# A gated graph network step on one core: the adjacency product as seven block products

## The diff under test

The 1024x1024 by 1024x256 product of a turn is cut in 2x2 blocks and formed from seven block products in place of eight (Strassen's scheme in Winograd's form), 12 matmuls each (`block_products`), in every turn but the first; the first keeps the direct aggregate. Sums of adjacency blocks (S1 to S4) are built and split once, in the first turn; sums of node blocks (T1 to T4) every turn, and their sums after the products (C11, C22, C12) pass through a buffer `held`. SBUF has one home (`STREAM`) for the blocks A11 and A22, of 2 MB each with both parts: they are saved to DRAM in the first turn, and in each later turn A22 is reloaded after the first product and A11 after the seventh. The `z` gate stays in PSUM, `h_hi` moves from VectorE to ScalarE, the rows of a finished batch are scaled and stored by GpSimd, and several buffers are shared (`rbuf` serves as `blocks`, `x_res` also as the first exchange buffer, `agg` holds r*h after its last read).

```diff
+        adj_ops = sb("adj_ops", [P, 2, 2, KC, CHUNKS, CH], F32R)
...
+        adj_sums = sb("adj_sums", [P, KT, CHUNKS, CH], F32R)
...
+        saved = [nc.dram_tensor(f"saved_{q}", [P, 2, KC, CH], F32, kind="Internal").ap() for q in ("A11", "A22")]
...
+            sp.dma_start(saved[0], whole_home(STREAM)).then_inc(s_A11, DMA)
+            sp.dma_start(saved[1], whole_home(S4)).then_inc(s_A22, DMA)
...
+                    sp.wait_ge(s_A22, DMA)
+                    sp.wait_ge(s_P[1], g)
+                    sp.dma_start(whole_home(STREAM), saved[1]).then_inc(s_A22, DMA)
...
+                    sp.wait_ge(s_prep, EXCHANGE * (g + 2))
+                    load_x_res(n)
+                if prepare and not first:
+                    sp.wait_ge(s_P[4], g)
+                    sp.dma_start(whole_home(STREAM), saved[0]).then_inc(s_A11, DMA)
...
+            def normalise_and_store(n):
                 rows(n, slice(0, KT))
-            pool.wait_ge(s_out, B - 1)
+                pool.wait_ge(s_shift, n + 1)
+                for k in range(KT):
+                    row = nc.gpsimd.tensor_scalar(x_res[:, k, :], x_res[:, k, :], rstd[:, k:k + 1], shift[:, k:k + 1],
+                                                  ALU.mult, ALU.add)
+                row.then_inc(s_out, 1)
+                pool.wait_ge(s_out, n + 1)
+                pool.dma_start(out[n, :, :].rearrange("(k p) d -> p k d", p=P), x_res[:]).then_inc(s_stored, DMA)
+                pool.wait_ge(s_stored, DMA * (n + 1))
+                nc.gpsimd.memset(large_home[:], 0.0).then_inc(s_res_free, 1)
...
+            def block_product(ps, m, hi, lo, adds=False):
+                node = tiles[:, TILE[m]]
+                for k in range(KC):
+                    cols = slice(k * P, (k + 1) * P)
+                    for n, (low, mov) in enumerate(((0, hi), (1, hi), (0, lo))):
+                        last = nc.tensor.matmul(ps, node[:, low, cols], mov[:, k, :], start=not adds and k == n == 0,
+                                                stop=k == KC - 1 and n == 2, skip_group_check=adds)
+                return last
...
                 if j >= 4:
                     pe.wait_ge(s_adj_lo, 2 * (j - 1 if j >= 6 else 4))
+                    pe.wait_ge(s_adj_f, 2 * (j - 2 if j >= 6 else j - 3))
...
+                def block_products():
+                    pe.wait_ge(s_cand, nth4(g - 1, 0, 0))
+                    pe.wait_ge(s_A11, DMA * g)
+                    pe.wait_ge(s_op_lo["B11"], g)
+                    block_product(X, "B11", home(STREAM, 0), home(STREAM, 1)).then_inc(s_P[1], 1)
+                    pe.wait_ge(s_cand, nth4(g - 1, 0, 1))
+                    pe.wait_ge(s_op_lo["B21"], g)
+                    block_product(Z, "B21", home(A12, 0), home(A12, 1)).then_inc(s_P[2], 1)
+                    pe.wait_ge(s_S_lo, 4)
+                    pe.wait_ge(s_held1, g)
+                    pe.wait_ge(s_op_lo["T2"], g)
+                    block_product(X, "T2", S2_hi, S2_lo, adds=True).then_inc(s_P[6], 1)
+                    pe.wait_ge(s_cand, nth4(g - 1, 1, 0))
+                    pe.wait_ge(s_op_lo["T1"], g)
+                    block_product(Y, "T1", S1_hi, S1_lo).then_inc(s_P[5], 1)
+                    pe.wait_ge(s_held2, g)
+                    pe.wait_ge(s_op_lo["T3"], g)
+                    block_product(X, "T3", home(S3, 0), home(S3, 1), adds=True).then_inc(s_P[7], 1)
+                    pe.wait_ge(s_held5, g)
+                    pe.wait_ge(s_op_lo["B22"], g)
+                    block_product(Y, "B22", home(S4, 0), home(S4, 1), adds=True).then_inc(s_P[3], 1)
+                    pe.wait_ge(s_C22, g)
+                    pe.wait_ge(s_A22, DMA * (g + 1))
+                    pe.wait_ge(s_op_lo["T4"], g)
+                    block_product(X, "T4", home(STREAM, 0), home(STREAM, 1), adds=True).then_inc(s_P[4], 1)
...
+                def do_R(c):
+                    pe.wait_ge(s_h_lo, nth(g, c))
+                    pe.wait_ge(s_step, nth(g - 1, c))
+                    product(slot[2 + c], weight("u3"), halves(moving(c, 0), moving(c, 1)), closes=False
+                            ).then_inc(s_S, 1)
+                    pe.wait_ge(s_C_lo[c][0], g + 1)
+                    pe.wait_ge(s_C_lo[c][1], g + 1)
+                    product(slot[2 + c], weight("w4"), aggregate(c), opens=False).then_inc(s_R, 1)
...
-                do_Z(0)
+                    block_products()
+                    for c in range(CHUNKS):
+                        do_R(c)
                 if prepare:
-                    do_Z(1)
                     for c in range(CHUNKS):
+                        do_Z(c)
                         V_from_aggregate(c)
-                        V_from_h(c).then_inc(s_V, 1)
+                    for c in range(CHUNKS):
+                        V_from_h(c)
...
+            def adj_whole(j):
+                for h in range(2):
+                    act.wait_ge(s_adj_lo, 2 * j + h + 1)
+                    copy(whole_columns(j, h), turned(j, h)).then_inc(s_adj_f, 1)
...
                 def z(c):
                     act.wait_ge(s_Z, nth(g, c))
                     for a in range(DT):
-                        gate = nc.scalar.activation(zbuf[c][:, a, :], gate_slot(pos, c)[:, a, :], ACT.Sigmoid,
+                        gate = nc.scalar.activation(slot[2 + c][:, a, :], slot[2 + c][:, a, :], ACT.Sigmoid,
                                                     bias=bias[:, 0, a:a + 1])
                     gate.then_inc(s_z, 1)
+                def rh_hi(c):
+                    act.wait_ge(s_rh, nth(g, c))
+                    if prepare:
+                        act.wait_ge(s_Va, nth(g, c))
+                    else:
+                        act.wait_ge(s_S, nth(g - 1, c))
+                    for k in range(DT):
+                        copy(rh_part(c, 0, not prepare)[:, k, :], gates(c)[:, k, :]).then_inc(s_rh_hi, 1)
                 def candidate(c, a):
-                    return nc.scalar.activation(rbuf[c][:, a, :], agg_slot(pos, c)[:, a, :], ACT.Tanh,
-                                                bias=bias[:, 2, a:a + 1])
+                    return nc.scalar.activation(gates(c)[:, a, :], slot[c][:, a, :], ACT.Tanh, bias=bias[:, 2, a:a + 1])
...
+                def B11_hi():
+                    if first:
+                        act.wait_ge(s_A, 2)
+                    else:
+                        act.wait_ge(s_P[4], g)
+                    if fresh:
+                        act.wait_ge(s_xin, DMA * (2 * p + (2 if pos == 0 else 3)))
+                    else:
+                        act.wait_ge(s_prep, EXCHANGE * (g + 2))
+                    copy(operand("B11", 0), natural(0, 0, fresh)).then_inc(s_op_hi["B11"], 1)
...
+                def sums_hi():
+                    act.wait_ge(s_A22, DMA)
+                    copy(home(S4, 0), S4_f).then_inc(s_S_hi, 1)
+                    act.wait_ge(s_S_lo, 1)
+                    copy(S1_hi, S1_f).then_inc(s_S_hi, 1)
+                    act.wait_ge(s_S_lo, 2)
+                    copy(S2_hi, S2_f).then_inc(s_S_hi, 1)
+                def half():
+                    act.wait_ge(s_P[1], g)
+                    act.wait_ge(s_op_lo["T1"], g)
+                    act.wait_ge(s_T["T2"], g)
+                    copy(held_1, X).then_inc(s_held1, 1)
+                    act.wait_ge(s_T["T4"], g)
+                    copy(tiles[:, TILE["T4"], 0, :], held_5).then_inc(s_op_hi["T4"], 1)
+                    act.wait_ge(s_P[2], g)
+                    act.wait_ge(s_T["T3"], g)
+                    copy(tiles[:, TILE["T3"], 0, :], held_2).then_inc(s_op_hi["T3"], 1)
+                    act.wait_ge(s_P[6], g)
+                    act.wait_ge(s_op_lo["T3"], g)
+                    copy(held_2, X).then_inc(s_held2, 1)
+                    if pos in (0, 1):
+                        act.wait_ge(s_prep, EXCHANGE * (g + 1))
+                    else:
+                        act.wait_ge(s_h, nth(g - 2, 0))
+                    h_hi(0)
+                    act.wait_ge(s_C11, g)
+                    C_hi(0, 0, Z)
+                    act.wait_ge(s_P[5], g)
+                    act.wait_ge(s_op_lo["T4"], g)
+                    copy(held_5, Y).then_inc(s_held5, 1)
+                    act.wait_ge(s_P[7], g)
+                    if pos not in (0, 1):
+                        act.wait_ge(s_h, nth(g - 2, 1))
+                    h_hi(1)
+                    act.wait_ge(s_C22, g)
+                    C_hi(1, 1, held_5)
+                    act.wait_ge(s_C12, g)
+                    C_hi(0, 1, Y)
+                    act.wait_ge(s_P[4], g)
+                    C_hi(1, 0, X)
...
+                if prepare and not first:
+                    B11_hi()
+                    T1_T2_hi()
+                r(0)
+                if first:
+                    sums_hi()
+                    B11_hi()
+                    T1_T2_hi()
...
+                def blocks_of_next_x():
+                    dve.wait_ge(s_xin, DMA * (2 * p + (2 if pos == 0 else 3)))
```

(330 more changed lines are left out.)

443 lines of the change are left out of this document (218 added, 225 removed).

## The computation

```python
h = x                                        # (8, 1024, 256)
for _ in range(3):
    a_in = a_out = einsum('nm,bmd->bnd', adj, h)
    av = concatenate([a_in, a_out], -1)
    z = sigmoid(av @ w3_w.T + w3_b + h @ u3_w.T + u3_b)
    r = sigmoid(av @ w4_w.T + w4_b + h @ u3_w.T + u3_b)
    hv = tanh(av @ w5_w.T + w5_b + (r * h) @ u5_w.T + u5_b)
    h = (1 - z) * h + z * hv
out = layernorm(x + h)
```

## Where the time went without the edit

| | us |
|---|---|
| time, median of 3 runs | 1213.89 (1213.43 to 1214.35) |
| profiled execution, its own time | 1214.36 |
| its span | 1212.6 |
| PE busy | 1196.2 (99%) in 5421 matmuls |
| PEld, DVE, ACT, POOL busy | 995.9, 632.5, 369.9, 18.8 |
| the chain that ended last | PE 97%, DVE 1%, DMA 1% |
| DMA moved | 64.83 MB, mean 53 GB/s |

### One profiled run, no edit

The page is one execution under the profiler, slowest core; times in us unless marked ns, Lnnn a source line. Parts: engine busy times, 40 slices in busy tenths (PEclk is TensorE's granted clock), DMA queues, the critical chain, the costliest instruction groups (busy, mean ns, idle before and its releaser), DMA issues.

```text
span 1212.6 us, 13321 instructions
## 1 busy us (share of the span) xinstructions
PE 1196.2 (99%) x5421; PEld 995.9 (82%) x5421; DVE 632.5 (52%) x691; ACT 369.9 (31%) x518; POOL 18.8 (2%) x30
## 2 busy tenths in 40 slices
PE   9999999999999999999999999999999999999995
PEld 9888888888888888888888888888888888888884
DVE  5554462555664625446657254462665644625465
ACT  4414133133332331312324314133153331331314
POOL 1000000000000000000000000000000000000000
PEclk9999999999999999999999999999999999999998
DMA  9220100102414001011232310100124411001012
GB/s 301 74 76 2 35 24 12 35 1 60 139 47 139 16 21 35 1 35 29 76 104 71 104 35 1 35 23 12 35 78 120 117 33 35 16 20 36 1 35 69
DMA packets 51608, 64.83 MB, mean 53 GB/s; under 512 B 8791, under 2 KB 33889, under 8 KB 51553
## 3 DMA queue, kind: packets, MB, share of 16 engines
q1 hardware_dynamic: 51392, 64.00, 18.6%
q0 software_dynamic: 160, 0.01, 0.0%
HBM read 23.07 MB, written 8.39 MB: 26 GB/s over the span
## 4 chain that ended last, share of the span: by engine, by line
PE 97%; DVE 1%; DMA 1%; ACT 0%; issue 0%; SPq 0%; POOL 0%; ACTq 0%; POOLq 0%; DVEq 0%
PE slot L394 95%; PE slot L415 2%; DMA rbuf<-in_adj_dram 1%; PE slot L431 0%; DVE stats L775 0%; DVE x_in L764 0%; PE slot L441 0%; DVE rbuf L753 0%; SPq L270 0%; DVE hnat_lo L670 0%; DVE rbuf L749 0%; ACT adjT_hi L559 0%; POOL rstd L371 0%; ACT hnat_hi L559 0%; DVE zbuf L755 0%
## 5 line engine op out<-in xcount | busy, mean ns | idle before, releaser
L394 PE MATMUL slot<-adjT_hi,hnat_hi 128*128 128x512 f32 x736 | 286.5, 389 | 0.0
L394 PE MATMUL slot<-adjT_hi,hnat_lo 128*128 128x512 f32 x736 | 286.3, 389 | 0.0
L394 PE MATMUL slot<-adjT_lo,hnat_hi 128*128 128x512 f32 x736 | 286.3, 389 | 0.0
L559 ACT ACTIVATE agg_hi<-slot 128x1024 fp32r<-128x1024 f32 x48 | 49.4, 1029 | 434.2 <-PE slot L394 424.7
L394 PEld LDWEIGHTS slot<-adjT_hi,hnat_hi 128*128 128x128 f32 x736 | 138.1, 188 | 29.0 <-issue 0.5
L394 PEld LDWEIGHTS slot<-adjT_lo,hnat_hi 128*128 128x128 f32 x736 | 138.1, 188 | 28.8
L394 PEld LDWEIGHTS slot<-adjT_hi,hnat_lo 128*128 128x128 f32 x736 | 138.2, 188 | 28.6
L670 DVE TENSOR_TENSOR agg_lo<-slot,agg_hi 128x1024 fp32r<-128x1024 f32 x48 | 58.8, 1224 | 187.6 <-ACT agg_hi L559 187.6
L851 DVE TENSOR_TENSOR rbuf<-rbuf,hT 128x1024 f32<-128x1024 f32 x48 | 58.5, 1219 | 120.9 <-ACT rbuf L635 120.9
L622 ACT ACTIVATE rbuf<-slot,bias 128x512 f32<-128x512 f32 x96 | 61.0, 685 | 166.1 <-PE slot L394 166.1
L635 ACT ACTIVATE rbuf<-slot,bias 128x512 f32<-128x512 f32 x96 | 60.8, 685 | 143.4 <-PE slot L394 143.4
(11 more groups left out here) (104 smaller groups left out, 1757.2 us busy)
## 6 DMA issues: line engine op xcount, KB each, us to landing
h_nodes<-blocks SPq DMA_DIRECT2D x368, 64.0 KB, 2.0
hT<-blocks SPq DMA_DIRECT2D x128, 64.0 KB, 2.0
x_in<-in_x_dram SPq DMA_DIRECT2D x7, 1024.0 KB, 5.2
x_res<-in_x_dram SPq DMA_DIRECT2D x7, 1024.0 KB, 5.7
out_dram<-x_res SPq DMA_DIRECT2D x7, 1024.0 KB, 4.4
zbuf<-in_adj_dram SPq DMA_DIRECT2D x2, 512.0 KB, 3.8
rbuf<-in_adj_dram SPq DMA_DIRECT2D x2, 512.0 KB, 6.7
x_in<-in_x_dram SPq DMA_DIRECT2D x2, 512.0 KB, 8.5
```

The source lines that it names most:

```text
L394: last = nc.tensor.matmul(ps[:, a, :], s, m, start=opens and n == 0, stop=closes and n == len(todo) - 1, skip_group_check=continues)
L559: return nc.scalar.activation(dst, src, ACT.Copy)
```

## Measured

The kernel now needs 3.8% less time.

The changed kernel takes 1167.32 us (median of 4 runs, 1166.38 to 1167.97), the kernel before 1213.66 us beside it: a ratio of 0.9617 (95% interval 0.96 to 0.9633), 46.3 us less. The forecast was 1170 us.

The account below looks back on a forecast made before the run. The prediction took TensorE to bound every turn, its matmuls back to back: 1213.9 - 62.6 = 1151.3 us, plus 19 us of losses in the first and batch-finishing turns, gives 1170 us, between 1152 and 1198.

Parts of the forecast that it names:

- 276 matmuls, twelve in each of 23 turns: TensorE's chain in 23 turns: 12 of 96 adjacency matmuls go from each, 276 x 0.2267 = 62.6 us less.
- 12 us to the first turn: First turn, ahead of the second gate: ScalarE's double adjacency copies and the sums with their splits cost about 12 us.
- 7 us to the turns that finish a batch: Batch-finishing turns: GpSimd's scaling and store must free x_res before VectorE goes on; a few us each, about 7 in all.
- the reload of A22 in time: Each later turn: 2 MB reload beside the exchange, 3 MB in some 10 us, within five products, 13.6 us.
- The strongest rival: Reload at lone-load pace, exchange behind it: some 3 us late in 23 turns, 69 us, about 1220 us; slower had 0.05.
- two times 5.2 us and 5 us: The rival's reload time: 2 MB at the lone megabyte's 5.2 us each, then the exchange megabyte's 5 us.
- the 19 us that the forecast charged elsewhere: Losses added to 1151.3 us: about 12 us in the first turn and about 7 in batch-finishing turns.

## Afterwards

### Why the prediction was right

The kernel was forecast at 1170 us and took 1167.32. The main cause of the gain is the count of matmuls on an engine that did not wait. The forecast took 276 matmuls, twelve in each of 23 turns, times 0.2267 us = 62.6 us away, because in the kernel before TensorE's matmuls stood back to back for 1150.76 us. The trace shows the same pitch after the change and 46.24 us for a plain turn of 204 matmuls. With twelve matmuls put back into each of 23 turns, and all the rest of the change kept, the kernel took 1228.06 us, 60.7 us more than the changed kernel's 1167.32. So the rest of the change as a whole (z in PSUM, the moved casts, scaling on GpSimd, 94 MB of reloads) gave nothing; by itself it cost some 14 us, 1228.06 against 1214.07 of the kernel before beside it.

The forecast charged 12 us to the first turn, where ScalarE's double copies and the splits of the adjacency sums stand ahead of the second gate (R of the second half of the nodes, which TensorE's next matmuls wait for). It was 10.3: the second turn began at 80.19 us, where 42.68 + 120 x 0.2267 = 69.9 would have been without waits. The wait for the second gate is 7.5 us, one for the first gate 0.5 us, and the half clock behind the long wait cost 2.2 us, a part that the forecast did not name. So the place was right, the waits were 4 us shorter than the charge, and that the clock made up half of this is luck. Nor is its price fixed: in four profiles with the same wait of 7.5 us the first 24 matmuls behind it took 7.08 to 8.49 us, 1.6 to 3.1 us over 5.44.

ScalarE splits the adjacency sums ahead of that gate, in lockstep with VectorE: it stood 3.9 us until VectorE had made the low part of one sum, which VectorE began only at 59.11 us, behind the next batch's transposes, r*h and node sums, its work from 53.55 us on. Another order on VectorE was not tried. The chain of waits names sixteen DMA issues at this place, but with three of the splits left out, and the sixteen DMAs kept, the wait fell to 1.7 us, the clock did not fall, and the time was 1160.35 us.

It charged 7 us to the turns that finish a batch, where the buffer x_res must come free before VectorE may go on. It was 4.7 in three of them, of which 3.4 come from x_res: at the first, GpSimd's scaling (6.28 us) and the store (10.10 us) end at 328 us of the trace, VectorE's transposes of the next batch wait for that, and the aggregate's split behind them reaches TensorE 0.8 us late. Either without the reloads (1163.95 us) or without seven eighths of the scaling (1164.89 us) those waits are gone. The other 1.2 us stay in both, and their cause is open.

It expected the reload of A22 in time, at 10 us against the 13.6 us of five block products, and it landed in 10.2 us at the median and 11.6 at most. The strongest rival, a reload and exchange some 3 us late in every turn, 1220 us, did not come: without any reload a plain turn is still 46.24 us. Its sum was loose as well: two times 5.2 us and 5 us are 15.4 us, 1.8 us over 13.6, and the 1220 us leave out the 19 us that the forecast charged elsewhere. What the reload does touch is the length of its neighbours: the store of 1 MB from GpSimd's queue takes 10.1 us beside it and 5.9 us without it. The Trainium skill, "DMA: Bandwidth & Descriptors", section "Issuing engines are not separate DMA queues", says that DMAs run on the same 16 engines whichever engine starts them, and interleave; the trace agrees, 10.1 against 5.9 us.

The sum from the traces: 62.6 - 10.3 - 4.7 = 47.6 us, against 47.1 us between the two spans (1212.6 and 1165.5). Of the 19 us of losses that the forecast charged, 15.0 came.

### What to carry to other kernels

Where one engine's instructions stand back to back through the whole kernel, the worth of fewer instructions is their number times the pitch read from the trace, and the question left is whether every new sum, copy and reload meets its date: compare each one's landing time with the products that lie between. Look for losses outside the steady turns, in the one-time preparation and where a shared buffer must come free. Judge a date by the slowest landing and not by the median: with the twelve matmuls put back, A22's reload landed in 10.4 us at the median, but in 13.7 us beside a store, against a room of 13.6 us, and TensorE waited for it.

### What the hardware showed that was not expected

After 7.5 us without matmuls TensorE's granted clock stood at half, 1.2 GHz, and the matmuls behind the wait started 0.43 us apart for some 4 us, in place of 0.227; a wait of 1.7 us left it whole. What the half clock cost differed between profiles of the same wait, from 1.6 us (the run without reloads) to 3.1 us (the run without seven eighths of the scaling), which is a difference between runs that no edit here explains. A matmul of 512 columns in float32r keeps a pitch of 0.2267 us at the full clock, in both kernels. The Trainium skill, "TensorE: Matmul & The Clock Gate", section "Wait — 56ns, not 53.3ns?", gives 215.7 ns for N = 512, which no stretch here reached. GpSimd took 792 ns for a scaling of 128x256 that ScalarE did in 596 ns before the change. A DMA of 64 KB from SBUF to SBUF went from 2.0 to 5.6 us, issue to landing, with 2 MB reloads beside it, and back to 2.0 us without them.
